# First weight conversions on VectorE, contexts 1 and 2 split in two halves, and a new order of steps

## What was changed

In the opening VectorE now writes the high half of each chunk of the value weights, just before the low half of the context's chunk; ScalarE keeps the context's high halves alone. Contexts 1 and 2 are split in two parts of two chunks each, with a semaphore step for each part, and a projection waits for the part that its next chunk needs. The matmul that sums the weight magnitudes writes bank 5 instead of bank 6: it waits for the projections' copies, no longer for the last maximum; the first weighted values in banks 6 and 7 take over the wait for the exponent sums, and those of the next group the wait for the mean. The copies of layer 1 values wait for the network's second products only for context 1. The listings of all stages are in a new order; that of layer 0's maxima and that of the first network are shown. In the layer 0 attention listing, not shown, the loads of t6, t7 and K1 come later (behind `P.0.0`), the one of V1 goes to the network's listing, and `A.0.0` comes from there.

```diff
 LAYER0_MAXIMA = """
-    const opening ctx.1 V.0.0.0 s.norm0.0 V.0.1.0 w.K0 load.c1 V.0.2.0 V.0.3.0 load.K0 s.norm0.1 s.norm0.2 load.x0
-    load.c2 V.0.0.1 n.norm0.0 V.0.2.1 ctx.2 load.Q0 V.0.3.1 s.norm0.3 load.a0 maskin load.a2 n.norm0.1 n.norm0.2
-    n.norm0.3 K.0.0.0 w.Q0 V.0.1.1 X.0.0 load.a1 X.0.1 K.0.1.2 X.0.2 X.0.3 K.0.0.2 abs.0 Q.0.0 load.a3 K.0.0.1 Q.0.1
-    K.0.2.1 M.0.0.0.1 M.0.0.3.0 M.0.0.0.0 load.a4 abs.1 K.0.1.0 abs.2 M.0.0.2.0 M.0.0.3.1 K.0.1.1 M.0.0.2.1
-    M.0.1.2.1 abs.3 load.a5 K.0.2.2 M.0.1.2.0 M.0.1.3.1 M.0.0.1.0 Q.0.2 M.0.0.1.1 rows.0.0 M.0.1.3.0 K.0.3.0
-    M.0.1.0.1 M.0.1.1.0 Q.0.3 bias.0 M.0.1.1.1 M.0.1.0.0 abs.4 K.0.2.0 M.0.2.1.1 M.0.2.3.0 load.a6 K.0.3.2 M.0.2.1.0
-    M.0.2.3.1 V.0.2.2 load.a7 M.0.2.0.1 M.0.2.2.1 rows.0.1 abs.5 M.0.2.0.0 K.0.3.1 M.0.3.0.1 abs.6 M.0.3.0.0
-    M.0.3.3.0 V.0.0.2 M.0.3.2.1 abs.7 M.0.3.2.0 load.O0 M.0.3.3.1 M.0.2.2.0 V.0.1.2 M.0.3.1.1 M.0.3.1.0 w.O0 V.0.3.2
+    const opening ctx.1 V.0.0.0 V.0.1.0 load.c1 w.K0 s.norm0.0 V.0.2.0 s.norm0.1 V.0.3.0 n.norm0.0 V.0.2.1 load.K0
+    V.0.0.1 n.norm0.1 load.x0 s.norm0.2 load.c2 load.Q0 V.0.3.1 load.a1 load.a0 ctx.2 s.norm0.3 V.0.1.1 n.norm0.2
+    n.norm0.3 w.Q0 K.0.0.1 K.0.0.0 X.0.0 X.0.1 X.0.2 X.0.3 load.a2 K.0.0.2 Q.0.0 Q.0.1 abs.0 K.0.1.2 K.0.1.1
+    M.0.0.3.1 M.0.0.0.1 load.a4 M.0.0.2.0 K.0.2.2 M.0.0.0.0 M.0.0.3.0 K.0.1.0 maskin load.a3 abs.1 M.0.1.3.0
+    M.0.1.1.0 K.0.2.1 M.0.1.2.1 M.0.0.1.1 M.0.0.2.1 Q.0.2 abs.2 M.0.1.3.1 bias.0 M.0.1.0.1 K.0.3.0 M.0.0.1.0 load.a5
+    M.0.1.2.0 Q.0.3 rows.0.0 M.0.2.3.1 abs.3 K.0.3.2 M.0.2.3.0 M.0.1.1.1 M.0.2.1.1 K.0.2.0 M.0.1.0.0 load.a6 V.0.1.2
+    M.0.2.2.1 load.a7 M.0.3.0.0 M.0.2.2.0 rows.0.1 abs.4 K.0.3.1 M.0.3.3.1 abs.5 M.0.2.0.0 V.0.3.2 load.O0 abs.6
+    M.0.3.2.0 M.0.2.0.1 M.0.3.3.0 V.0.2.2 M.0.3.2.1 M.0.2.1.0 M.0.3.1.1 M.0.3.1.0 abs.7 M.0.3.0.1 w.O0 V.0.0.2
 """
...
 LAYER0_NET = """
-    A.0.0 U.0.1 K.1.1.0 K.1.0.1 R.0.2 Z.0.0 A.0.1 U.0.2 K.1.0.2 R.0.3 Z.0.1 G.0.0 U.0.3 load.Q1 b2 A.0.2 Z.0.2 G.0.1
-    A.0.3 Z.0.3 K.1.1.1 G.0.2 bias.1 s.norm1.0 mask s.norm1.1 s.norm1.2 n.norm1.0 w.V1 n.norm1.1 G.0.3 n.norm1.2
-    s.norm1.3 load.O1 w.Q1 n.norm1.3 K.1.3.1 K.1.1.2
+    Z.0.0 U.0.2 A.0.1 b2 K.1.3.1 K.1.2.0 load.V1 Z.0.1 R.0.3 G.0.0 U.0.3 A.0.2 G.0.1 Z.0.2 A.0.3 K.1.3.0 K.1.0.2
+    Z.0.3 G.0.2 s.norm1.0 w.V1 s.norm1.1 s.norm1.2 n.norm1.0 G.0.3 s.norm1.3 n.norm1.1 n.norm1.2 load.Q1 n.norm1.3
+    load.O1 w.Q1 K.1.2.1 mask
 """
...
     XS = [st for st in STEPS if st[0] == "X"]
     x_done, xhi_made, xlo_made = count("x_done", XS), count("xhi_made", XS), count("xlo_made", XS)
     w_hi_made, w_lo_made = count("w_hi_made", W_NAMES), count("w_lo_made", W_NAMES)
-    ctxhi_made, ctx_made = count("ctxhi_made", range(1, NC)), count("ctx_made", range(1, NC))
+    CTX_PARTS = [(c, part) for c in range(1, NC) for part in range(2)]
+    ctxhi_made, ctx_made = count("ctxhi_made", CTX_PARTS), count("ctx_made", CTX_PARTS)
     maxmm_done = count("maxmm_done", MAXIMA)
     max_made = count("max_made", MAXIMA)
     GROUPS = [(l, g) for l in range(2) for g in range(NG)]
...
         elif name[0] == "d":
             eng.wait_ge(down_done, int(name[1]) + 1)
         elif name[0] == "c":
-            after(eng, ctx_made, int(name[1]))
+            after(eng, ctx_made, (int(name[1]), 1))
         elif name[0] == "a":
             after(eng, abs_made, int(name[1]))
         elif name[0] == "t":
...
             def context_ready(c):
                 if c == 0:
                     after(pe, c0lo_made, KC - 1)
-                else:
-                    after(pe, ctx_made, c)
+
+            def chunk_ready(c):
+
+                def ready(k):
+                    if c > 0 and k % 2 == 0:
+                        after(pe, ctx_made, (c, k // 2))
+                return ready
 
             def pair_free(st):
 
...
                     context_ready(c)
                     keys = slice(S * c + P * s, S * c + P * s + P)
                     mm = product(dst, lambda k: ctx_hi[:, k, keys], lambda k: ctx_lo[:, k, keys],
-                                 lambda k: w_hi[:, ws, k, :], lambda k: w_lo[:, ws, k, :])
+                                 lambda k: w_hi[:, ws, k, :], lambda k: w_lo[:, ws, k, :], ready=chunk_ready(c))
                 else:
                     cols = slice(P * st[2], P * st[2] + P)
                     if kind == "K":
                         context_ready(st[3])
                         span = slice(S * st[3], S * st[3] + S)
                         src_hi, src_lo = ctx_hi[:, :, span], ctx_lo[:, :, span]
+                        ready = chunk_ready(st[3])
                     else:
                         after(pe, xlo_made, ("X", l, KC - 1))
                         src_hi, src_lo = xT[:, 0, :, :], xT[:, 1, :, :]
+                        ready = None
                     mm = product(dst, lambda k: w_hi[:, ws, k, cols], lambda k: w_lo[:, ws, k, cols],
-                                 lambda k: src_hi[:, k, :], lambda k: src_lo[:, k, :])
+                                 lambda k: src_hi[:, k, :], lambda k: src_lo[:, k, :], ready=ready)
                 mm.then_inc(pair_done.sem, 1)
 
             def transpose_x(st):
...
                     elif g == 1:
                         after(pe, v_made, last_of("V", l))
                         after(pe, lo_made, last_of("Q", l))
+                        pe.wait_ge(mean_made, 1)
                     elif l == 1:
                         pe.wait_ge(x2_made, NT)
                         summed_pairs(l, (3,))
                     else:
-                        pe.wait_ge(mean_made, 1)
+                        summed_pairs(l, (3,))
 
                 for q0, q1, c in SPANS:
                     for i in range(HG):
...
                 elif st[0] == "means":
 
                     pe.wait_ge(tot_made, 1)
-                    summed_pairs(0, (3,))
-                    after(pe, max_made, last_of("M", 0))
-                    nc.tensor.matmul(bank[6][:, 0:2], ones[:, :], wtot[:, :], start=True, stop=True).then_inc(tot_psum, 1)
+                    for kind, made in (("K", lo_made), ("Q", lo_made), ("V", v_made)):
+                        after(pe, made, last_of(kind, 0))
+                    nc.tensor.matmul(bank[5][:, 0:2], ones[:, :], wtot[:, :], start=True, stop=True).then_inc(tot_psum, 1)
                 elif st[0] in "PO":
                     project_out(st)
                 elif st[0] == "R":
...
                         act.wait_ge(c0_landed[k], 16)
                         nc.scalar.activation(ctx_hi[:, k, 0:S], chunked(slot("c0"))[:, k, :], ACT.Copy)\
                             .then_inc(c0hi_made.sem, 1)
-                        act.wait_ge(v0_landed[k], 16)
-                        nc.scalar.activation(w_hi[:, W_SLOT["V0"], k, :], chunked(slot("V0"))[:, k, :], ACT.Copy, scale=WS)\
-                            .then_inc(v0hi_made.sem, 1)
                 elif st[0] == "w":
                     name = st[1]
                     ws = W_SLOT[name]
...
                 elif st[0] == "ctx":
                     c = st[1]
                     landed(act, f"c{c}")
-                    nc.scalar.activation(ctx_hi[:, :, S * c:S * c + S], chunked(slot(f"c{c}")), ACT.Copy)\
-                        .then_inc(ctxhi_made.sem, 1)
+                    for part in range(2):
+                        ks = slice(2 * part, 2 * part + 2)
+                        nc.scalar.activation(ctx_hi[:, ks, S * c:S * c + S], chunked(slot(f"c{c}"))[:, ks, :], ACT.Copy)\
+                            .then_inc(ctxhi_made.sem, 1)
                 elif st[0] == "X":
                     after(act, x_done, st)
                     if st == ("X", 1, 0):
...
                 elif st[0] == "V":
                     l, s, c = st[1:]
                     after(act, pair_done, st)
-                    if l == 1 and (s, c) == (0, 0):
-                        act.wait_ge(f2_done, NT)
+                    if l == 1:
                         after(act, u_made, u_names[-1])
+                        if c == 1:
+                            act.wait_ge(f2_done, NT)
                     nc.scalar.activation(v[:, SC * c + s, :], bank[pair_bank(st)], ACT.Copy).then_inc(v_made.sem, 1)
                 elif st[0] == "abs":
                     j = st[1]
                     landed(act, f"a{j}")
                     if j == 0:
-                        after(act, ctx_made, 2)
+                        after(act, ctx_made, (2, 1))
                         after(act, w_lo_made, "Q0")
                     if j >= 4:
                         after(act, abs_made, j - 4)
...
                 after(dve, abs_made, 7)
                 nc.vector.tensor_reduce(wtot[:, :], wabs[:, :, :], AX, ALU.add).then_inc(tot_made, 1)
                 dve.wait_ge(tot_psum, 1)
-                nc.vector.tensor_scalar(wmean[:, :], bank[6][:, 0:2], 1.0 / (D * F), QUANT_MIN, ALU.mult, ALU.max)\
+                nc.vector.tensor_scalar(wmean[:, :], bank[5][:, 0:2], 1.0 / (D * F), QUANT_MIN, ALU.mult, ALU.max)\
```

(45 more changed lines are left out.)

## What the kernel has to compute

```python
x = x + xattn0(layernorm(x), ctx, ctx, W_Q, b_Q, W_K, b_K, W_V, b_V, W_O, b_O)   # softmax(q k / sqrt(32)) v
x = x + ffn0(layernorm(x), w1, b1, w2, b2)      # bitlinear(gelu(bitlinear(x)))
x = x + xattn1(layernorm(x), ctx, ctx, mask, Wq, bq, Wk, bk, Wv, bv, Wo, bo)
x = x + moe(layernorm(x), router_indices, routing_weights, gate_up, gate_up_b, down, down_b)
# bitlinear(x, w, b): act_quant(rmsnorm(x)) @ weight_quant(w).T + b
# weight_quant(w): scale = 1 / clip(mean(abs(w)), 1e-5); clip(round(w * scale), -1, 1) / scale
# act_quant(x): scale = 127 / clip(max(abs(x)), 1e-5); round(x * scale) / scale, row by row
```

## The kernel as it stood

| what | value |
|---|---|
| time, median of 3 | 431.47 us (430.94 to 431.66) |
| profiled execution, its time | 435.19 us |
| profiled execution, span of its slowest core (core 0) | 433.3 us, mean granted clock 0.988 |
| spans of cores 1 to 7 | 424.0 to 428.6 us, granted clock 0.995 to 1.000 |
| TensorE busy, core 0 | 406.1 us (94%) |
| VectorE busy | 330.8 us (76%) |
| ScalarE busy | 230.4 us (53%) |
| GpSimd busy | 51.5 us (12%) |
| core 0 from 12 to 30 us | PE 18.00 of 18.00 us, granted clock 1.00 |
| core 0 from 60 to 103 us (layer 0 maxima) | PE 38.54 of 43.00 us, granted clock 0.88 |
| core 4 from 60 to 103 us | PE 40.09 of 43.00 us, granted clock 0.96 |
| core 0 from 200 to 235 us (first network) | PE 30.35 of 35.00 us, DVE 33.67 of 35.00 us |

### Its profile

The page is one execution under the profiler, slowest core; times in us unless marked ns, Lnnn a source line. Parts: engine busy times, 40 slices in busy tenths (PEclk is TensorE's granted clock), DMA queues, the critical chain, the costliest instruction groups (busy, mean ns, idle before and its releaser), DMA issues.

```text
span 433.3 us, 8249 instructions; the slowest of 8 cores (424.0 to 433.3 us)
## 1 busy us (share of the span) xinstructions
PE 406.1 (94%) x3361; PEld 216.6 (50%) x3361; DVE 330.8 (76%) x456; ACT 230.4 (53%) x260; POOL 51.5 (12%) x91
## 2 busy tenths in 40 slices
PE   3999979979899998998898899999999999999996
PEld 1445434423455543444444444444655548777883
DVE  3386478949778889999999779896069667998963
ACT  5466441326899961238776341258799924344510
POOL 9342000000000001420514500000000000000000
PEclk9999989969999999999999999999999999999999
DMA  8996698696456555264302646000014797699710
GB/s 224 304 329 195 164 243 205 133 245 202 137 185 238 154 195 194 72 100 109 132 17 59 171 108 231 2 0 3 2 28 170 243 349 262 189 330 330 257 63 24
DMA packets 44679, 71.50 MB, mean 165 GB/s; under 512 B 4297, under 2 KB 16586, under 8 KB 44514
## 3 DMA queue, kind: packets, MB, share of 16 engines
q1 hardware_dynamic: 44642, 70.97, 55.1%
HBM read 57.22 MB, written 1.05 MB: 134 GB/s over the span
## 4 chain that ended last, share of the span: by engine, by line
PE 74%; ACT 8%; DVE 7%; issue 4%; DMA 3%; SPq 2%; POOL 1%; DVEq 0%; ACTq 0%
PE banks L555 12%; PE banks L557 12%; PE banks L556 12%; PE banks L857 6%; PE banks L696 5%; PE banks L724 5%; PE banks L671 5%; ACT probs L1010 4%; PE banks L729 3%; PE banks L791 3%; DVE maxima L1136 3%; PE banks L809 3%; ACT raw L988 2%; DMA k_stack<-stage 2%; PE banks L771 1%
## 5 line engine op out<-in xcount | busy, mean ns | idle before, releaser
L1136 DVE TENSOR_REDUCE maxima<-banks 128x2 f32<-128x1024 f32 x64 | 74.4, 1215 | 7.3 <-PE banks L671 7.2
L1010 ACT ACTIVATE probs<-banks 128x1024 f32<-128x1024 f32 x64 | 61.8, 1024 | 6.9 <-PE banks L696 6.6
L963 ACT ACTIVATE stage<-banks,qkv_bias 128x512 f16<-128x512 f32 x32 | 22.0, 687 | 79.8 <-PE banks L557 79.5
L1376 DVE SCALAR_TENSOR_TENSOR stage<-banks,qkv_bias,stage 128x512 f16<-128x512 f32 x32 | 23.7, 745 | 22.6 <-ACT stage L963 22.6
L671 PE MATMUL banks<-k_stack,q_stack 97*128 97x512 f16 x128 | 33.7, 390 | 6.9 <-DVE maxima L1136 3.7
L696 PEld LDWEIGHTS banks<-q_stack,k_stack 99*128 99x128 f16 x384 | 25.3, 98 | 29.1 <-ACT probs L1010 21.2
L555 PE MATMUL banks<-ctx_hl,w_hi 128*128 128x512 f16 x96 | 37.8, 394 | 0.5 <-issue 0.5
L557 PE MATMUL banks<-ctx_hl,w_lo 128*128 128x512 f16 x96 | 37.8, 394 | 0.0
L556 PE MATMUL banks<-ctx_hl,w_hi 128*128 128x512 f16 x96 | 37.8, 393 | 0.0
L696 PE MATMUL banks<-q_stack,k_stack 99*128 99x128 f16 (+1 forms) x384 | 35.5, 238 | 2.1 <-ACT probs L1010 1.6
L724 PE MATMUL banks<-probs,v 128*32 128x128 f32 (+1 forms) x768 | 34.4, 312 | 0.0
(11 more groups left out here) (201 smaller groups left out, 871.3 us busy)
## 6 DMA issues: line engine op xcount, KB each, us to landing
raw<-in_gu SPq DMA_DIRECT2D x10, 1024.0 KB, 6.4
k_stack<-stage SPq DMA_DIRECT2D x72, 128.0 KB, 3.6
raw<-in_w1T SPq DMA_DIRECT2D x6, 1024.0 KB, 6.1
raw<-in_w2T SPq DMA_DIRECT2D x6, 1024.0 KB, 7.0
v<-in_gu SPq DMA_DIRECT2D x6, 1024.0 KB, 12.1
raw<-in_w SPq DMA_DIRECT2D x5, 1024.0 KB, 5.3
k_stack<-in_dw SPq DMA_DIRECT2D x5, 1024.0 KB, 9.2
q_stack<-stage SPq DMA_DIRECT2D x24, 128.0 KB, 3.2
```

Source lines behind the costliest of these rows:

```text
L1010: nc.scalar.activation(probs[:, i_st % 2, 2 * j:2 * j + 2, :], pairs[j][:, :, :], ACT.Exp, scale=SCALE).then_inc(exp_done.sem, 1)
L1136: nc.vector.tensor_reduce(maxima[:, g, 2 * j:2 * j + 2, t:t + 1].rearrange("p h o -> p (h o)"), pairs[MAX_PAIR[st]][:, :, :], AX, ALU.max) ...
L1376: nc.vector.scalar_tensor_tensor(stage[:, j % STAGES, 1, :], bank[pair_bank(st)], bias, stage[:, j % STAGES, 0, :], ALU.add, ALU.subtract) ...
```

## Expected

TensorE, busy 406.1 of 433.3 us, was taken to set the end, so only its idle time could be won. Conversion -0.2, new order -1.5, extra VectorE passes and load collisions +0.5 made -1.2 us: 430.3 us, within 427.6 to 433.0.

## On the chip

The edit cost 1.4% of the run time.

The changed kernel takes 438.44 us (437.68 to 439.57, 4 runs) beside 431.57 us for the kernel before (medians, 6.9 us apart). The ratio is 1.0144, 95% interval 1.0108 to 1.018, so it is 1.4% slower, about 6 us. Ratios and intervals here are estimated from fast runs alone (runs in which neither half of the chip falls behind at a lower clock), and can differ from the quotient of the medians by up to 0.15%. In the profiled executions the cores' spans are 429.8 to 436.0 us, where before they were 424.0 to 433.3 us: seven cores take 2.7 to 9.7 us longer, and core 0, the slowest before, takes 3.5 us less.

The account below looks back on a forecast made before the run.

Parts of the forecast that it names:

- the length of the conversion: Opening: a weight conversion of 0.63 us on ScalarE becomes at most 0.69 us on VectorE, or somewhat shorter; gain 0 to 0.3 us.
- When VectorE starts: Opening: VectorE's conversion starts when the weights land by DMA, the same moment as ScalarE's did.
- Low halves one pass later: Opening: low halves come one VectorE pass later, but TensorE takes them only behind the next chunk's high products; nothing lost.
- contexts in two parts: Split contexts: win almost nothing, as TensorE is busy for all 18.00 us from 12 to 30 us.
- the value copies of layer 1 that wait for less: Layer 1: the copies stand behind the transposes in the listing, so relaxing their wait is worth nothing by itself.
- Bank 5 for the means: Means' matmul: a wait for the last maximum goes, but the 0.8 us there ended with VectorE's sum of magnitudes, which stays.
- The new order: Layer 0's maxima and first network: fills a tenth to a fifth of 9.9 us of waits, 1 to 2 us.
- The way to the other side: Layer 0's maxima: new order starves them of a k_stack landing again, another 2.6 us, 434 us; chance of slower overall 0.23.

## Looking back

### Why the prediction was wrong

**The main cause.** The prediction said 430.3 us, faster; measured was 438.44 us against 431.57. VectorE's new `tensor_scalar`, which writes the first high half of the value weights, was held by GpSimd's memset of three rows of `k_stack` (10.33 us, from 3.02 to 13.35 us): it took 9.07 us, where the pass itself takes 0.42 us. TensorE needs its result for the first matmul, and so began at 13.78 us. The conversions on VectorE put alone into the kernel before made it 1.48% slower (ratio 1.0148, 1.0115 to 1.0182), the whole change 1.44%; with the conversion given back to ScalarE and all else of the change kept the ratio was 1.0008 (0.9974 to 1.0042). The memset moved behind the four conversions (ratio 1.0025; the first pass took 0.43 us) and the conversions in a form with two inputs (1.0022; 0.69 us) each took the hold away as well.

**The step that failed: the length of the conversion.** The prediction took a conversion on VectorE to be at most 0.69 us, the length of the context's low half beside it, and set it down as a gain of 0.2 us; the first one took 9.07 us and made the kernel about 6 us slower. The row of that low half was read rightly, and it did run beside the memset. But it was a `TENSOR_TENSOR` with two tensors read, and the new instruction is a `TENSOR_SCALAR` with one. A bound taken from another form held for the time that the engine needs (0.42 us, less than 0.69) and not for the time until it may run. The row that would have warned stood in the same timeline: a GpSimd `MEMSET` of 10.33 us across the whole stretch in which the new work was to run. It had no reader on the critical path, so its length seemed to cost nothing. A little later the kernel before even shows GpSimd held up by VectorE (core 0, rows of the two engines):

```profile
3.02 10.33 POOL L1484 MEMSET k_stack<- 3x12288 f32 x1
...
22.92 2.26 DVE L1351 SCALAR_TENSOR_TENSOR w_lo<-probs,w_hi 128x2048 f16<-128x2048 f32 x1
23.16 2.07 POOL L1421 TENSOR_TENSOR var_eps<-meanvar,eps 128x1 f32<-128x1 f32 x1 [8.06 <-DVE meanvar L1081]
...
26.07 0.19 POOL L1421 TENSOR_TENSOR var_eps<-meanvar,eps 128x1 f32<-128x1 f32 x1 [0.22 <-DVE meanvar L1081]
...
26.71 0.54 DVE L1093 TENSOR_SCALAR q_stack<-q_stack,meanvar,rstd 128x512 f32<-128x512 f32 x1
26.87 0.42 POOL L1421 TENSOR_TENSOR var_eps<-meanvar,eps 128x1 f32<-128x1 f32 x1
```

GpSimd's addition on 128x1 takes 0.19 us by itself. Begun beside a two-input pass of VectorE it took 2.07 us and ended 0.05 us behind that pass (25.23 against 25.18 us); beside a `TENSOR_SCALAR` it took 0.42 us and ended 0.04 us behind it. It is so on every core; with the conversions on VectorE put into this kernel, where that two-input pass came later, the same first addition took 0.19 us.

The Trainium skill tells of this in "SBUF — State Buffer", section "Who interferes with whom": VectorE and GpSimd share a pair of ports; a VectorE instruction in a two-port mode and one of GpSimd exclude each other, "Whoever issues first gets the shared pair for the whole instruction; the other **fully blocks**". This case's trace agrees: the memset had begun first, and the pass ended 0.28 us behind it, the second pass 0.29 us behind the second memset; beside the `TENSOR_SCALAR` at 26.71 us it was GpSimd that came second and waited. The same section says that a VectorE instruction with two SBUF inputs contends with GpSimd's reads and not with an instruction that only writes; the two-input passes of 0.69 us beside the memset, in the kernel before and in the run with the conversion in that form, agree, and so does GpSimd's addition, which reads, at 2.07 us beside the two-input pass. "VectorE: DVE Perf Modes", section "Mode 2×_2P — use both read ports for one tensor", says that `tensor_scalar` on float32 gets its two results per cycle from the second port; the 0.42 us against 0.69 us fit that. By that the speed and the hold would have one source; the runs don't part the speed from the hold, so this is argued and not shown.

**When VectorE starts: right.** The pass began when the weights landed, at 4.56 us, as forecast. The view of waits even names that DMA for it, and shows the 9 us as VectorE's busy time. This hold isn't drawn as idle time: VectorE's busy time rose from 330.8 us (core 0) to 340.8 us (core 3), and by 9.4 to 10.3 us on every core.

**How 8.3 us of late start became about 6 us.** On the slowest cores (core 0 before, core 3 after) the first matmul came at 13.78 in place of 5.46 us, 8.3 us later, but the first ordinary projection, behind the 48 matmuls of the opening, 5.95 us later:

```profile
5.46 1.87 PE L588 MATMUL banks<-w_hi,ctx_hl 128*128 128x512 f16 x4 [5.46 <-ACT w_hi L933]
...
20.91 0.38 PE L555 MATMUL banks<-w_hi,ctx_hl 128*128 128x512 f16 x1
```

```profile
26.86 0.38 PE L557 MATMUL banks<-w_hi,ctx_hl 128*128 128x512 f16 x1
```

Of the difference of 2.4 us, 1.0 us is a wait of TensorE for the second chunk, 1.14 us before and 0.16 us now, since the later chunks had landed long ago. The other 1.4 us is the rate of the matmuls: these of 512 columns followed each other every 0.43 us (1.2 GHz) at first, some 18 of them before and some 11 or 12 now, and every 0.215 us (2.4 GHz) from then to the projection; the granted clock reads 1.00 in both stretches. These counts differ from core to core; as a mean over the eight cores the first matmul came 8.5 us later and the projection 6.4 us later. The kernel is slower by 6.2 us by the ratio and 6.9 us by the medians, so the stages behind the opening hid nothing of it that can be seen.

**Low halves one pass later, contexts in two parts: no cost or gain seen, as forecast.** With VectorE converting and the memset moved behind it, the low halves do come one pass later, and on all eight cores TensorE waited in its first 40 us for high halves alone, 6.1 to 6.9 us. For the split contexts, and for the value copies of layer 1 that wait for less, there is only the run with ScalarE converting and all the rest kept: a ratio of 1.0008.

**Bank 5 for the means: right.** The matmul's wait for VectorE's sum of magnitudes stayed, at 1.1 us where it was 0.8 us.

**The new order: the forecast gain wasn't shown.** It stood in the sum with 1.5 us won and 0.5 us given back. On core 4 the waits outside the opening hardly fell, from 16.3 to 16.0 us (sums of the view of what TensorE waited for), as some went and others came: for the maxima `DMA k_stack<-stage` fell from 2.4 to 0.2 us, and this came, in the changed kernel:

```profile
PE banks L680 <- issue: 3.1, 3, 2.2
...
PE banks L557 <- DVE xT L1385: 1.5, 2, 1.1
```

As a mean over the eight cores the sum went from 15.6 to 14.9 us, where single cores lie between 11.9 and 17.0 us. The time with all of the change except the conversion is 0.26% below to 0.42% above the kernel before, by the interval. A gain of 1 us (0.23%) is at the edge of that and can't be called shown; the order is also no part of the loss.

**The way to the other side that the prediction named** was a k_stack landing missed in the maxima, at 434 us. The loss came from the opening instead, and was larger.

### What to carry to other kernels

Before work goes to VectorE, look at what GpSimd has in flight in that stretch, long memsets of constants in an opening above all: a one-input float32 pass from SBUF to SBUF can wait for the end of such an instruction, here 9.07 us for a pass of 0.42 us. Put such a memset behind the work, or use a two-input form at 0.69 us, or leave the pass to ScalarE at 0.63 us; with all three the ratio to the kernel before was 1.0008 to 1.0025. The two-input form is a way out only beside a GpSimd instruction that writes and doesn't read, as a memset: a GpSimd addition took 2.07 us in place of 0.19 us beside such a pass. A duration is to be taken from a row of the same form of instruction, and a busy row several times as long as its equals is to be read as a wait.

### What the runs showed of the hardware

- The hold is for each instruction, and goes both ways: the held pass got in between two memsets that stood one behind the other, and the second memset then took 2.08 us where it took 1.80 us in the kernel before.
- The memset's length went by its columns, not its rows: 12288 columns on 3 partitions took 10.33 us, 2048 on one 1.80 us, 0.84 and 0.88 ns each.
- GpSimd is held by VectorE too: an addition on 128x1 that takes 0.19 us took 2.07 us beside a VectorE pass with two inputs from SBUF (2.26 us, begun 0.24 us before it), in the kernel before.
- One chip gave the kernel before 431.6 us and another 443.4 us, with granted clocks near 1.00 and near 0.96; the late start cost about the same share on both: the whole change 1.44% on the first, the conversions on VectorE alone 1.48% on the second.
